# Three banks for the scores and four for the jobs between the steps, scores two steps ahead

## The chip, the cores and the metric

The kernel runs on all eight cores of one Trainium2 chip, one batch element on each core, with the weights repeated on every core. The metric is the device time in microseconds (us) of the slowest core. The cores do not talk to each other.

## What is computed

One transformer layer: cross attention over a context of 1601 rows with 16 heads, and a feed-forward part with quantised weights and activations. Per core:

```python
h = layernorm(x)                                 # 256 x 256
q = rmsnorm((h @ Wq).reshape(256, 16, 128), gq)
k = rmsnorm((ctx @ Wk).reshape(1601, 16, 128), gk)
v = (ctx @ Wv).reshape(1601, 16, 128)
attn = softmax(q @ k.T / sqrt(128))              # per head, over 1601
x = x + (attn @ v).reshape(256, 2048) @ Wo
x = x + bitlinear(layer_norm(gelu(silu(bitlinear(layernorm(x), w1, b1)))), w2, b2)
```

## The kernel before

The context is cut into `NT` = 13 tiles of 128 rows (the last has 65), the heads into `U` = 8 pairs. A step n = 13u + t is one pair u and one tile t; there are `STEPS` = 104. The keys are not formed for the scores: the turned queries go through the pair's key weights first (`qp_hi`, `qp_lo`), and scores are products with the raw context. Numbers are split in an upper and a lower bfloat16 half, so that a product is three matmuls (`product`, lines 1161 to 1163).

A step on each engine:

- TensorE writes the scores into one of `S_RING` = 4 banks (`scores`), does the jobs of the step, and adds the weighted context of an earlier step into bank 4 (`weighted`). The loop runs n from -`LAG`: `scores(n + LAG)`, the jobs of `AT[n]`, `weighted(n)`, with `LAG` = `S_RING` - 1 = 3. `scores(n)` waits for the exponentials of step n - `S_RING`.
- ScalarE (line 524) turns the scores into `p_f` in two halves; its loop does `exponentials(n)`, then `copy_o` where a pair is complete, then its part of the jobs of `AT[n - LAG]`, then a piece of the sums or roundings of the feed-forward weights.
- VectorE makes the lower half `p_lo` (`p_lower`, line 685), then does other preparations that are tied to step numbers, its part of the jobs of `AT[n - LAG]`, then adds `p_f` into `acc` (`add_up`, line 882), then up to three small operations from a list (`fill`), such as the scales of keys and queries. The steps that `f32_tiles` names (in pairs 5 to 7) have no `p_lo`: there TensorE takes `p_f` in float32.

A job is a piece of other work, kept in the table `AT` by hand: `k` (a projection of keys for their norms, squares by ScalarE), `q` (a projection of queries), `turn` (queries turned, `qT_lo` by VectorE), `wk` (through the key weights, `through_wk`), `wvo` (value and output weights multiplied, `wvo_lo` by VectorE), `den` (sums for the softmax), `out` (output of a pair, taken by VectorE). Job i writes the bank `bank_at(i)`: the first 14 take all eight banks in turn, the later ones banks 5, 6 and 7 in turn. `bank_free` makes TensorE wait until the last job in that bank has been read. Each engine takes its work strictly in the order of its loop. The feed-forward part follows when all steps are done.

Of the kernel before, what the change touches and what calls it, by code (L numbers as in the profile page):

```python
# [23 lines left out]
def xattn_ffn(nc, x, ctx, ctxT, Wq, Wk, WkT, WvT, Wo, gq, gk, w1T_in, b1, ln_g, ln_b, w2T_in, b2, out):  # L24
# [9 lines left out]
    NT = -(-SK // P)  # L34
# [12 lines left out]
    LAST = U - 1  # L47
    STEPS = U * NT
    OUTPUT_STEPS = ((0, 1), (2, 3))
    S_RING = 4  # L50
    LAG = S_RING - 1
    LO_RING = 6
    CT_TILES = 5
    CT_COLS = ((0, CT_TILES * P), (CT_TILES * P, NT * P))
    CT_CUTS = (CT_TILES, 8, NT)
    BANK_O, JOB_BANKS = 4, (5, 6, 7)
    BUSY = (18, 8, 14, 5)
    WARM_UP = 16

# [9 lines left out]
    BEFORE = [("x", 0, 0), ("x", 1, 0), ("q", 0, 0), ("q", 1, 0)] + [("k", t, g) for t, g in k_all[:5]]  # L69
# [48 lines left out]
    def bank_at(i):  # L118


        return i % 8 if i < len(BEFORE) else JOB_BANKS[i % 3]

    def last_in(b, i):


        return max((k for k in range(i) if bank_at(k) == b), default=None)
# [18 lines left out]

        return () if u < 5 else (3, 6, 9) if u == 5 else (4, 9)

    O_AT = NT + 2

    ACC_TILES = NT - 1  # L150

# [1 line left out]
    with es:  # L153
# [89 lines left out]
        def rows_of(t):  # L243
            return REST if t == NT - 1 else P
# [190 lines left out]
        def _(act):  # L435
# [8 lines left out]
            def square(i):  # L444
                job = JOBS[i]
                kind, t, g = job
                n = square_no(job)
                src = bank[:, bank_at(i), :]
                act.wait_ge(projected, n + 1)
                if kind == "q" and g:  # L450
                    if t == 0:
                        act.wait_ge(q_turned, 2 * g)
                    copy(qf[:, t, :], src).then_inc(q_copied, 1)
                if job in BY_VECTOR:
                    m = vector_no(job)
                    if m >= SQ_RING:
                        act.wait_ge(reduced, m - SQ_RING + 1)
                    act.activation(sq[:, m % SQ_RING, :], src, ACT.Square).then_inc(squared, 1)
                else:
                    sums = n2k[:, g, 4 * t:4 * t + 4] if kind == "k" else n2q[:, g, 4 * t:4 * t + 4]  # L460
                    if n >= 2:
                        act.wait_ge(squared, n - 1)
                    for j in range(4):
                        h = slice(j * D, (j + 1) * D)
                        ins = act.activation(squares_out[:, n % 2, h], src[:, h], ACT.Square, accum_out=sums[:, j:j + 1])  # L465
                        if kind == "q" and g == 0 and j == 1:
                            ins.then_inc(q_half_squared, 1)
                            copy(qf[:, t, :], src).then_inc(q_copied, 1)
                    ins.then_inc(squared, 1)

            def x_upper(i, t):
                act.wait_ge(xln_turned, t + 1)
                copy(xlnT_hi[:, :, t * P:(t + 1) * P], bank[:, bank_at(i), 0:KC * P].rearrange("p (k q) -> p k q", k=KC)).then_inc(xT_hi_made, 1)
# [36 lines left out]
            def exponentials(u, t):  # L510

                rows, s = rows_of(t), (u * NT + t) % S_RING
                if u % 2 == 0 and t == 0:
                    act.wait_ge(rk_made, u // 2 + 2 if u else 1)
                elif u == 0 and t == K_PART:
                    act.wait_ge(rk_made, 2)
                act.wait_ge(scored, u * NT + t + 1)
                if u:
                    act.wait_ge(pv_done, (u - 1) * NT + t + 1)
                    act.wait_ge(added, adds(u - 1, t))  # L520
                g, at = u // 2, 4 * t + u % 2 * 2
                for j in range(2):
                    q = slice(j * SQ, (j + 1) * SQ)
                    e = act.activation(p_f[0:rows, t, q], bank[0:rows, s, q], ACT.Exp,  # L524
                                       scale=rk[0:rows, g, at + j:at + j + 1], bias=guard[0:rows])
                e.then_inc(expd, 1)

            def copy_o(u):
                act.wait_ge(pv_done, (u + 1) * NT)
                if u >= 2:  # L530
                    act.wait_ge(out_done, 2 * (u - 1))
                for q in (slice(0, SQ), slice(SQ, W)) if u == LAST else (slice(0, W),):
                    copy(o_f[:, u % 2, q], bank[:, BANK_O, q]).then_inc(o_copied, 1)
# [92 lines left out]
            for n in range(STEPS + LAG):  # L626
                if n < STEPS:
                    exponentials(n // NT, n % NT)
                if n >= O_AT and (n - O_AT) % NT == 0:
                    copy_o((n - O_AT) // NT)  # L630
                for _ in AT.get(n - LAG, ()):
# [29 lines left out]
        def _(dve):  # L661
# [22 lines left out]
            def lower(dst, src, hi, made):  # L684
                dve.tensor_tensor(dst, src, hi, ALU.subtract).then_inc(made, 1)  # L685
# [202 lines left out]
            def o_lower(u):  # L888
                for i, q in enumerate((slice(0, SQ), slice(SQ, W)) if u == LAST else (slice(0, W),)):
                    dve.wait_ge(o_copied, u + 1 + i)  # L890
                    lower(o_lo[:, u % 2, q], o_f[:, u % 2, q], o_hi[:, u % 2, q], o_split)
# [195 lines left out]
            for n in range(STEPS + LAG):  # L1087
# [11 lines left out]
                if n == 5:  # L1099
                    c_upper(C_CUT, NT)  # L1100
                    dve.wait_ge(c_hi_made, 2)
                    lower(c_lo[:, C_CUT:NT, :], ctx_f[:, C_CUT:NT, :], c_hi[:, C_CUT:NT, :], c_split)
                if n >= O_AT and (n - O_AT) % NT == 0:
                    o_lower((n - O_AT) // NT)
                for _ in AT.get(n - LAG, ()):
# [52 lines left out]
        def _(pe):  # L1158
# [137 lines left out]
            def scores(n):  # L1296
                u, t = n // NT, n % NT
                rows, s = rows_of(t), n % S_RING
                if n >= S_RING:
                    pe.wait_ge(expd, n - S_RING + 1)  # L1300
                else:
# [154 lines left out]
```

## Time and profile before

| | us |
|---|---|
| median of 3 runs | 268.56 |
| lowest and highest run | 268.39, 271.29 |
| profiled execution | 267.85 |
| its span (slowest core; cores from 263.8) | 266.1 |
| TensorE busy (share of the span) | 240.5 (90%) |
| VectorE busy | 226.7 (85%) |
| ScalarE busy | 216.0 (81%) |
| GpSimd busy | 9.1 (3%) |

The span runs from the first to the last instruction of the slowest core, and the profiled execution's own time is 1.75 us more. The steps lie from 24.7 us to about 230 us of the span. PE is TensorE, PEld its weight load, DVE VectorE, ACT ScalarE. Matmuls are pipelined and their ends are modelled, so that the rows of matmuls that follow one another overlap.

### The profile page before, as it was taken

To read this page: it belongs to the slowest core of one execution; us is meant where nothing else is said; L and a number is where in the kernel's file an instruction comes from. 1 tells how busy PE (TensorE), PEld (TensorE's weight loads), DVE (VectorE), ACT (ScalarE), POOL (GpSimd) and SP (SyncE) were. 2 spreads that over 40 slices of the span, in tenths; PEclk is the share of its full clock that TensorE was granted. 3 is DMA by queue.
4 is the path that set the end of the run, shared out by engine and by line. 5 is a ranking of instruction groups with operands and counts; after the bars stand their busy time and mean duration, and the time that the engine had idled before them with its cause. 6 is when DMAs were issued, how large, how long until landed. Compare 5 with 4: busy or idle time off the path is not lost.

```text
span 266.1 us, 4338 instructions; the slowest of 8 cores (263.8 to 266.1 us)
## 1 busy us (share of the span) xinstructions
PE 240.5 (90%) x1214; PEld 116.8 (44%) x1214; DVE 226.7 (85%) x523; ACT 216.0 (81%) x756; POOL 9.1 (3%) x19
## 2 busy tenths in 40 slices
PE   8597999998999999998999999999999999984193
PEld 2243434444454454444454454455554445431041
DVE  3469599999898678798797899999999988899895
ACT  2297999999879998999779878899799996617763
POOL 2211500000000000000000000000000000000000
PEclk9999999999999999999999999999999999999779
DMA  6999970000000000000000004900000000000001
GB/s 126 289 209 331 293 229 18 2 0 0 2 2 0 0 1 2 0 1 4 0 0 2 1 0 124 340 12 0 0 4 1 0 2 0 0 0 1 0 2 39
DMA packets 5609, 13.58 MB, mean 51 GB/s; under 512 B 399, under 2 KB 2642, under 8 KB 5074
## 3 DMA queue, kind: packets, MB, share of 16 engines
q1 hardware_dynamic: 5582, 13.31, 17.4%
q8 instruction: 10, 0.16, 0.2%
q14 instruction: 13, 0.11, 0.1%
q10 hardware_dynamic: 4, 0.00, 0.0%
HBM read 13.04 MB, written 0.26 MB: 50 GB/s over the span
## 4 chain that ended last, share of the span: by engine, by line
PE 54%; DVE 18%; ACT 16%; issue 6%; DMA 3%; POOL 1%; DVEq 0%; SPq 0%; ACTq 0%; POOLq 0%
PE bank L1161 16%; PE bank L1163 16%; PE bank L1162 15%; ACT squares_out L465 8%; ACT p_f L524 5%; DMA wq_all<-in_Wq 3%; DVE acc L882 3%; PE bank L1323 2%; DVE p_lo L685 2%; PE bank L1249 1%; DVE p_f L1015 1%; DVE f_am L1017 1%; PE bank L1204 1%; DVE p_f L984 1%; DVE p_f L977 1%
## 5 line engine op out<-in xcount | busy, mean ns | idle before, releaser
L524 ACT ACTIVATE p_f<-bank,g_both,rk 128x256 f32<-128x256 f32 (+1 forms) x208 | 108.6, 598 | 18.9 <-PE bank L1163 17.7
L685 DVE TENSOR_TENSOR p_lo<-p_f 128x512 bf16<-128x512 f32 (+1 forms) x97 | 67.6, 698 | 16.0 <-ACT p_f L524 15.0
L465 ACT ACTIVATE squares_out<-bank 128x128 bf16<-128x128 f32 x224 | 60.9, 337 | 1.1 <-PE bank L1204 1.0
L882 DVE TENSOR_TENSOR acc<-acc,p_f 128x512 f32<-128x512 f32 (+1 forms) x88 | 59.9, 681 | 0.9
L465 ACT ACTIVATION_READ_ACCUMULATOR squares_out<-bank 128x1 f32 x224 | 54.6, 270 | 0.0
L1161 PE MATMUL bank<-qp_hi,cT_hi 128*128 128x512 bf16 (+1 forms) x104 | 39.3, 377 | 0.8 <-DVE qp_lo L685 0.8
L1163 PE MATMUL bank<-qp_hi,cT_lo 128*128 128x512 bf16 (+1 forms) x104 | 39.3, 378 | 0.0
L1162 PE MATMUL bank<-qp_lo,cT_hi 128*128 128x512 bf16 (+1 forms) x104 | 39.3, 378 | 0.0
L1161 PE MATMUL bank<-p_f,c_hi 128*128 128x512 bf16 (+1 forms) x97 | 37.6, 388 | 0.7 <-ACT o_f L437 0.5
L1163 PE MATMUL bank<-p_f,c_lo 128*128 128x512 bf16 (+1 forms) x97 | 37.6, 387 | 0.0
L1162 PE MATMUL bank<-p_lo,c_hi 128*128 128x512 bf16 (+1 forms) x97 | 36.6, 377 | 0.0
L1161 PE MATMUL bank<-wk_f,cT_hi 128*128 128x512 bf16 x52 | 20.2, 389 | 3.2 <-DVE wvo_lo L685 1.3
L1163 PE MATMUL bank<-wk_f,cT_lo 128*128 128x512 bf16 x52 | 20.1, 386 | 0.0
L1162 PE MATMUL bank<-wk_lo,cT_hi 128*128 128x512 bf16 x52 | 19.6, 377 | 0.0
L1371 PE MATMUL bank<-zeros,identb 128*128 128x512 bf16 x45 | 12.5, 436 | 7.8 <-DVEq L1016 7.8
L1162 PEld LDWEIGHTS bank<-qp_lo,cT_hi 128*128 128x128 bf16 (+1 forms) x104 | 10.1, 97 | 14.5 <-issue 2.0
L1161 PEld LDWEIGHTS bank<-qp_hi,cT_hi 128*128 128x128 bf16 (+1 forms) x104 | 10.1, 97 | 14.3 <-issue 1.4
L1163 PEld LDWEIGHTS bank<-qp_hi,cT_lo 128*128 128x128 bf16 (+1 forms) x104 | 10.1, 97 | 12.3
L1163 PEld LDWEIGHTS bank<-p_f,c_lo 128*128 128x128 bf16 (+1 forms) x97 | 9.3, 96 | 12.6
L906 DVE SCALAR_TENSOR_TENSOR x_res<-bank,rec,x_res 128x256 f32<-128x256 f32 x32 | 13.9, 476 | 0.6 <-PE bank L1163 0.5
L1161 PEld LDWEIGHTS bank<-p_f,c_hi 128*128 128x128 bf16 (+1 forms) x97 | 9.4, 97 | 10.3 <-ACT o_f L437 1.4
L1162 PEld LDWEIGHTS bank<-p_lo,c_hi 128*128 128x128 bf16 (+1 forms) x97 | 9.4, 97 | 9.0 <-issue 0.3
(188 smaller groups left out, 345.7 us busy)
## 6 DMA issues: line engine op xcount, KB each, us to landing
wq_all<-in_Wq SPq DMA_DIRECT2D x4, 512.0 KB, 13.5
wo_f<-in_Wo SPq DMA_DIRECT2D x1, 2048.0 KB, 17.6
wk_f<-in_Wk SPq DMA_DIRECT2D x4, 256.0 KB, 10.6
wvT<-in_WvT SPq DMA_DIRECT2D x1, 1024.0 KB, 14.8
wq_all<-in_w1T SPq DMA_DIRECT2D x1, 1024.0 KB, 7.1
wq_all<-in_w2T SPq DMA_DIRECT2D x1, 1024.0 KB, 10.1
ctx_f<-in_ctx SPq DMA_DIRECT2D x1, 768.0 KB
wkT_f<-in_WkT SPq DMA_DIRECT2D x1, 768.0 KB, 12.2
```

What stands on the lines that cost most here:

```text
L465: ins = act.activation(squares_out[:, n % 2, h], src[:, h], ACT.Square, accum_out=sums[:, j:j + 1])
L524: e = act.activation(p_f[0:rows, t, q], bank[0:rows, s, q], ACT.Exp, scale=rk[0:rows, g, at + j:at + j + 1], bias=guard[0:rows])
L685: dve.tensor_tensor(dst, src, hi, ALU.subtract).then_inc(made, 1)
L882: dve.tensor_tensor(acc[0:rows, u % 2, :], a, p_f[0:rows, t, :], ALU.add).then_inc(added, 1)
L906: ins = dve.scalar_tensor_tensor(out=x_res[:, c % QT, :], in0=bank[:, bank_at(i), j * DIM:(j + 1) * DIM], scalar=rec[:, u % 2, c:c + 1], i ...
L977: dve.scalar_tensor_tensor(out=f_a[:, t, cols], in0=bank[:, UP_BANK[t][c], :], scalar=f_s1[:, t:t + 1], in1=b1_bc[:, cols], op0=ALU.mult, ...
L984: dve.scalar_tensor_tensor(out=f_b[:, t, cols], in0=f_b[:, t, cols], scalar=1.0, in1=f_a[:, t, cols], op0=ALU.add, op1=ALU.mult).then_inc( ...
L1161: pe.matmul(dst, a_hi, b_hi, start=start, stop=False)
L1162: pe.matmul(dst, a_hi, b_lo, start=False, stop=False)
L1163: return pe.matmul(dst, a_lo, b_hi, start=False, stop=stop)
L1323: last = pe.matmul(dst, ctx_f[0:rows, t, :], p_f[0:rows, t, :], start=start, stop=stop)
L1371: pe.matmul(bank[:, b, :], identb[:], zeros[:], start=True, stop=True)
```

## The change

The scores take three banks instead of four (0, 1, 2), and so `LAG` is 2 instead of 3: TensorE writes the scores two steps ahead, and ScalarE and VectorE do their parts of a step's jobs two steps on. Bank 3 goes to the jobs, which now take four banks in turn. `O_AT`, the step at which a pair's result is copied out, was `NT + 2` = 15 and is `NT + LAG - 1` = 14, the same place against the last weighted sum of the pair. Through `LAG` the table changes as well: the five projections of the first group of keys that stood in steps -3, -2 and -1 stand in steps -2, -1 and 0, and `ROUND_AT` goes from 80 to 79.

```diff
-    S_RING = 4
+    S_RING = 3
     LAG = S_RING - 1
 ...
-    BANK_O, JOB_BANKS = 4, (5, 6, 7)
+    BANK_O, JOB_BANKS = 4, (5, 6, 7, 3)
 ...
     def bank_at(i):
-        return i % 8 if i < len(BEFORE) else JOB_BANKS[i % 3]
+        return i % 8 if i < len(BEFORE) else JOB_BANKS[i % 4]
 ...
-    O_AT = NT + 2
+    O_AT = NT + LAG - 1
```

## Rows read from the trace of the kernel before

**Rows 1.** Busy time by stretch: stretch, length, PE, PEld, DVE, ACT, POOL, PEclk, DMA, GB/s.

```profile
24.70:68.70 44.00, 42.13 (x203) 19.39 (x203) 38.67 (x85) 42.40 (x209) 4.46 (x3) 1.00 0.31 99
...
140.00:176.00 36.00, 35.79 (x187) 17.62 (x186) 32.47 (x71) 29.78 (x89) 0.00 (x0) 1.00 0.26 89
176.00:220.00 44.00, 43.52 (x229) 22.27 (x228) 41.20 (x75) 41.46 (x78) 0.00 (x0) 1.00 0.00 1
```

**Rows 2.** Timeline of PE: start, us, what, [idle before <-releaser]; gaps between the steps.

```profile
36.93 0.40 PE L1161 MATMUL bank<-wk_f,cT_hi 128*128 128x512 bf16 x1 [0.40 <-DVE qT_lo L850]
...
61.08 0.40 PE L1161 MATMUL bank<-wk_f,cT_hi 128*128 128x512 bf16 x1 [1.32 <-DVE wvo_lo L685]
...
124.75 0.40 PE L1161 MATMUL bank<-wk_f,cT_hi 128*128 128x512 bf16 x1 [0.76 <-ACT squares_out L465]
...
126.52 0.38 PE L1163 MATMUL bank<-qp_hi,cT_lo 128*128 128x512 bf16 x1
127.05 0.40 PE L1161 MATMUL bank<-wk_f,cT_hi 128*128 128x512 bf16 x1
```

**Rows 3.** Timeline of all engines: step 98 from its scores to its weighted sum.

```profile
218.77 0.38 PE L1161 MATMUL bank<-qp_hi,cT_hi 128*128 128x512 bf16 x1
...
219.62 1.02 ACT L524 ACTIVATE p_f<-bank,g_both,rk 128x256 f32<-128x256 f32 x2 [0.29 <-PE bank L1163]
...
220.67 0.69 DVE L685 TENSOR_TENSOR p_lo<-p_f 128x512 bf16<-128x512 f32 x1
...
224.86 0.39 PE L1161 MATMUL bank<-p_f,c_hi 128*128 128x512 bf16 x1
```

**Rows 4.** Timeline of all engines: steps 14 and 52, split and weighted sum.

```profile
59.74 0.68 DVE L685 TENSOR_TENSOR p_lo<-p_f 128x512 bf16<-128x512 f32 x1
60.34 0.68 DVE L685 TENSOR_TENSOR wvo_lo<-bank,wvo_hi 128x512 bf16<-128x512 f32 x1
...
64.41 0.39 PE L1161 MATMUL bank<-p_f,c_hi 128*128 128x512 bf16 x1
...
142.83 0.69 DVE L685 TENSOR_TENSOR p_lo<-p_f 128x512 bf16<-128x512 f32 x1
...
147.66 0.40 PE L1161 MATMUL bank<-p_f,c_hi 128*128 128x512 bf16 x1
```

**Rows 5.** Timeline of all engines: splits of steps 55 to 57, weighted sum of 57.

```profile
149.58 0.69 DVE L685 TENSOR_TENSOR p_lo<-p_f 128x512 bf16<-128x512 f32 x1
...
151.41 0.68 DVE L685 TENSOR_TENSOR p_lo<-p_f 128x512 bf16<-128x512 f32 x1
...
154.36 0.68 DVE L685 TENSOR_TENSOR p_lo<-p_f 128x512 bf16<-128x512 f32 x1
...
155.10 0.40 PE L1161 MATMUL bank<-p_f,c_hi 128*128 128x512 bf16 x1
```

**Rows 6.** Timeline of all engines: normalised queries, split and weighted sum of step 66.

```profile
170.36 1.29 DVE L827 TENSOR_TENSOR qf<-qf,rq 128x512 f32<-128x512 f32 x2 [0.21 <-DVEq L801]
...
171.57 0.69 DVE L685 TENSOR_TENSOR p_lo<-p_f 128x512 bf16<-128x512 f32 x1
...
172.31 0.40 PE L1161 MATMUL bank<-p_f,c_hi 128*128 128x512 bf16 x1 [0.17 <-DVE p_lo L685]
```

**Rows 7.** Timeline of all engines: last scores, last split, last weighted sums (steps 100 to 103).

```profile
226.84 0.38 PE L1161 MATMUL bank<-qp_hi,cT_hi 128*65 128x512 bf16 x1
...
227.49 1.02 PE L1323 MATMUL bank<-p_f,ctx_f 128*128 128x512 f32 x2
...
228.35 0.39 PE L1161 MATMUL bank<-p_f,c_hi 128*128 128x512 bf16 x1
...
228.74 0.69 DVE L685 TENSOR_TENSOR p_lo<-p_f 65x512 bf16<-65x512 f32 x1
229.01 0.39 PE L1161 MATMUL bank<-p_f,c_hi 128*128 128x512 bf16 x1
...
229.68 0.39 PE L1161 MATMUL bank<-p_f,c_hi 65*128 65x512 bf16 x1
```

**Rows 8.** Groups of instructions by line and shape: rounding of the weights.

```profile
L554 ACT ACTIVATE wq_all<-wq_all,round_up,w_inv 128x1024 f32<-128x1024 f32 x4 | 5.0, 1260 | 0.0
```

## The prediction

> **What bounds the kernel now.** I write S(n) for the scores of step n, W(n) for its weighted sum, exp(n) and p_lo(n) for what ScalarE and VectorE do between the two. First I read the busy time by stretch: from 24.7 us, where the steps begin, TensorE (first busy figure) is busy nearly all the time, 42.13 of 44 us, 35.79 of 36 and 43.52 of 44 [rows 1]. So a change inside the steps pays only where it takes away or adds an idle moment of TensorE; its amount of work stays what it was. VectorE is the close second: 32.47 of 36 us in the stretch from 140 to 176, 41.20 of 44 in the next [rows 1]. ScalarE is third, with 41.46 of 44 in the last of them.
>
> Second I read, over the same stretch, what TensorE waits for (the view of waits), and looked up the few places in its timeline [rows 2]. A row's end is modelled: 512 columns are drawn 0.38 to 0.39 us long but the next starts 0.22 us later, so the true gap is the bracket and 0.17 more. This gives 0.57 us at 36.9, 1.49 at 61.1 and 0.92 at 124.8; at 127.05 there is no bracket, but the start before is 126.52, so the gap is 0.31, and the same pattern stands once more at 68.7. Sum: 3.6 us. Behind each waits all that TensorE has in order: the rest of that job, then W(n) and the next S.
>
> Third I read one step from S to W, step 98 [rows 3]: S starts at 218.77, exp at 219.62, p_lo ends at 220.67 + 0.69 = 221.36, W starts at 224.86. The chain needs 2.6 us where nothing is in front of it; 6.1 us lie between the starts, so 3.5 us are slack. With a lookahead of two, one step of it goes. The shortest step is one S and one W: 0.65 us (226.84 to 227.49) and 0.66 us (228.35 to 229.01) [rows 7], so 1.3 us; a projection makes it 2.0 us.
>
> **Part 1: four banks for the jobs.** A job now waits for the reader of the fourth job before it, not the third. All five gaps are of this kind: each is a projection of keys that waits for its bank. At 61.1 (second projection of step 13) the third job before is `wvo` of step 11, and VectorE makes `wvo_lo` only after p_lo(14) [rows 4], for it takes the jobs of step 11 after the split of step 14. With four banks this projection needs that of step 10, whose squares are long done; the next one needs `wvo_lo`, which now comes before p_lo(14), since job results are taken two steps on, not three. Both parts help. At 124.8 (step 41) the squares of step 40 are needed, with four banks those of step 39. At 36.9, 68.7 and 127.05 the job three back is a turn, whose `qT_lo` comes three steps on; with four banks a projection before it is needed. At 36.9 the turn is taken earlier as well, but then the ten scale operations of VectorE end later and stand in front of p_lo(3), so W(3) waits about 0.2 us: 0.4 of 0.57 is left. Sum: 0.4 + 1.5 + 0.9 + 0.6 = 3.4 us gained. Bounds: 0, if ScalarE or VectorE, busy 42.40 and 38.67 of 44 us in the first stretch [rows 1], is what sets the pace there; 3.6, all gaps. I take 3.4, since W has 3 us or more of slack after the gaps of 61 and 125, so a gap closed is not at once another.
>
> The Trainium skill, "Perfetto Trace Analysis", section Optimizing Tensor Performance, says that independent groups of matmuls should rotate through different banks, so that the clearing of one lies beside the next one's matmuls. These gaps agree with it, and read alone it would speak for this change: about 3.4 us off.
>
> **Part 2: three banks for the scores.** S(n) waits for exp(n-3) where it waited for exp(n-4). TensorE has then already run W(n-3), which needs exp(n-3) itself: this wait is always over, and costs 0. Nor can it gain: the wait for exp(n-4) was over in the same way.
>
> **Part 3: the lookahead.** Before p_lo(n) VectorE must now do the jobs up to n-3, not n-4, and S(n) comes one S and one W (or one whole step) later. Where the slack was over 2 us nothing happens. It is 3 us or more in each of the 39 steps from 14 to 52: 64.41 - 60.42 = 4.0 us in the first, 147.66 - 143.52 = 4.1 in the last [rows 4]. So I cost them at 0.
>
> Steps 52 to 66 are the place where it hurts, since VectorE is the bound there. It has no idle moment from p_lo(55) at 149.58 on, and at step 57 the slack is 0.06 us: p_lo(57) ends at 154.36 + 0.68 = 155.04, W(57) starts at 155.10 [rows 5]. What starts this busy row is p_lo(55), released by exp(55). With S one step later, p_lo(54) stands at 149.58 and p_lo(55) at 151.41, where p_lo(56) stood: one step later by 1.83 us. The scale operations of the last group of keys move one step forward with their job and are done 0.2 us sooner, so p_lo(57) ends near 156.7 and W(57) starts 1.65 us late. Then the query projection of step 59 is 1.65 us late, its squares too, and the scales and the two normalisations (1.29 us for both, at 170.36 [rows 6]), which lay between p_lo(65) and p_lo(66), now lie in front of p_lo(65). Adding VectorE's operations up at their own pace (0.60 us each), p_lo(65) ends near 174.2; W(65) follows, and W(66), at 172.31 before with a slack of under 0.1 us, comes near 175.6. Loss: 3.3 us. Bounds: 1.2 us, if only one S and one W have to be made up and the rest goes into slack; 4.5 us, if both delays add in full (1.83 twice) with a step of 0.9 us for one more `wvo`. I take 3.3.
>
> Steps 67 to 98: slack is 0.7 to 4.5 us there, and VectorE's row goes on without a break. Once W(66) has waited, both are again in step, and only a job's operations come earlier: at most 0.8 us out of a slack that is larger in nearly every step. I take 0; the bound above is rival 2.
>
> The end: S(103) now stands behind W(100), not W(99). W(100) runs in float32 and takes 0.86 us (227.49 to 228.35, the start of W(101)). All behind S(103) moves by this: p_lo(103) ends at 229.43 before [rows 7], W(103) started at 229.68 with 0.25 us to spare. The other W's are one S (0.65 us) nearer, as that S is paid earlier: W(103) would arrive at 229.03 and waits for 230.29 + 0.05. Loss: 230.35 - 229.68 = 0.7 us. Bounds: 0.4 and 0.9.
>
> The feed-forward part and all before 24.7 us are unchanged: the same banks for the first 14 jobs, the same order. The weight sums and roundings keep their step numbers or move by one.
>
> **Sum.** -3.4 + 0 + 3.3 + 0 + 0.7 = +0.6 us. The profiled execution took 267.85 us (span 266.1 and 1.75 around it), so 268.4 us by its own time; the median of the runs is 268.56, 0.7 higher, which makes 269.2. I say 269.0 us, between the two and nearer to the median, in which the result is told.
>
> **Rivals.**
> 1. The gain alone. The delay at step 57 is absorbed, as exp(55) could start sooner than I think (ScalarE was held up by squares in front of it), and only the end loses: 268.56 - 3.4 + 0.7 = 265.9 us. For it: the gaps are plain, and their cause is a bank. Against it: the slack of 0.06 us at W(57) [rows 5] and of under 0.1 at W(66) [rows 6]. The Trainium skill's rule on rotating banks ("Perfetto Trace Analysis", Optimizing Tensor Performance) would have this result. 12 in 100.
> 2. Slower: ScalarE's weight rounding becomes the bound. From 193 to 216 us pieces of 1.26 us lie between the exponentials, four of them [rows 8] and four signs of about that length. With three steps of lookahead W has a slack of 1.5 to 3.4 us behind them; one step of 1.3 less leaves 0.2 to 2.1. It decides where ScalarE, with less in hand, starts an exponential behind a piece that it started ahead of one before: a middling slack of 0.85 us leaves 1.2 - 0.85 = 0.35 us uncovered, eight times 0.35 makes 2.8, and the sum of 0.6 and 2.8 gives 272.0 us. Against it: VectorE skips its split in the float32 steps, and so gives back 0.6 us in every fifth. 13 in 100.
> 3. The closed gaps come back: ScalarE and VectorE are so busy from 26 to 68 us that W waits in their place. Then the gain is 1.5 and the sum +2.5: 271.1 us. 7 in 100.
>
> **Chances.** Forecast 68 in 100, with 267.2 to 270.8 as its own range. The range for 8 in 10 goes from 266.3 to 271.4, cutting off about half of rivals 1 and 2. About 1% (2.7 us) is what a measurement of this kernel tells from no change: faster than 265.9 has 0.08, slower than 271.2 has 0.14, and 0.78 lies between.
>
> **What would show it.** Right: the waits of TensorE for `wvo_lo`, squares and `qT_lo` are gone; in their place stand waits for p_lo near steps 57 and 65, 1.3 to 1.7 us each, and one of about 0.7 at step 103; W(18) comes some 2.3 us earlier than one S less ahead of it would make it. Wrong on the loss: no wait for p_lo in the row of busy VectorE. Wrong on the gain: waits of W for p_lo before 130 us. Rival 2: waits for p_lo or exp from 193 to 216 us.

## The result, and the profile after

The changed kernel took 270.03 us (median of 20 runs, 268.81 to 275.46), the kernel before 268.91 us beside it (20 runs). The ratio is 1.0059, with an interval of 1.0041 to 1.0078: slower by some 1.6 us, and inside the 1% that was called "same". Ratios and their intervals, here and below, go by the executions in the faster of two states that the chip shows, medians by all. The profiled execution took 271.27 us, its span 269.5 us on core 4.

How long a core needs before its first scores differs from core to core in code that the change leaves alone: S(0) starts at 22.2 to 27.0 us here, at 22.6 to 24.7 in the trace of before. So stretches are compared from S(0) to the first of the matmuls that only keep TensorE busy (line 1371), behind the last output of the steps. In this text that is "the stretch of the steps". Timeline of PE of the changed kernel, core 4, its two ends, the waits between them that are named below, and the sums for the softmax:

```profile
27.00 0.39 PE L1161 MATMUL bank<-qp_hi,cT_hi 128*128 128x512 bf16 x1 [0.84 <-DVE qp_lo L685]
...
39.10 0.40 PE L1161 MATMUL bank<-p_f,c_hi 128*128 128x512 bf16 x1 [0.29 <-DVE p_lo L685]
...
62.10 0.39 PE L1161 MATMUL bank<-p_f,c_hi 128*128 128x512 bf16 x1 [0.17 <-DVE p_lo L685]
...
233.09 0.40 PE L1161 MATMUL bank<-p_f,c_hi 65*128 65x512 bf16 x1 [0.50 <-DVE p_lo L685]
...
234.42 0.18 PE L1259 MATMUL bank<-onesb,acc 128*128 128x1 bf16 x1 [0.49 <-DVE acc_lo L685]
...
236.40 0.81 PE L1371 MATMUL bank<-zeros,identb 128*128 128x512 bf16 x3
```

236.40 - 27.00 = 209.40 us here. The trace of core 4 lacks the record of the first matmul of line 1371 (17 stand there, 18 on core 5), so 0.22 us of this belong to that matmul, and the stretch took 209.18 us. Read from the rows in the same way, the stretch took 208.0 to 208.2 us on the eight cores before, and takes 209.1 to 209.4 us on cores 4 to 7 now, 209.5 to 210.4 on cores 0 to 3. In each profile of a kernel with two steps ahead two cores lack this record, here 2 and 4: their stretch reads 0.2 us too long, below as well (0.4 us where the clock is at half). What follows the stretch takes 33.3 to 33.5 us before and 32.6 to 33.3 after.

Busy time by stretch on core 4, for the same distances from S(0) as the stretches of [rows 1] (columns as there):

```profile
26.97:70.97 44.00, 43.27 (x208) 20.31 (x213) 38.54 (x86) 42.54 (x211) 4.47 (x3) 1.00 0.28 100
142.27:178.27 36.00, 32.65 (x164) 15.40 (x167) 32.14 (x70) 26.19 (x76) 0.00 (x0) 1.00 0.27 89
178.27:222.27 44.00, 43.59 (x226) 22.46 (x229) 39.49 (x72) 41.96 (x79) 0.00 (x0) 1.00 0.00 1
```

In the first stretch TensorE is busy 1.1 us more than in [rows 1]: the gaps were filled. In the second it is busy 3.1 us less: they came back there, in another form. The third is nearly as it was. (The trace of core 4 lacks 23 matmul records; on core 5, which has them, the three figures are 43.55, 32.95 and 43.84 us.)

What TensorE waits for on core 4 from 26 to 236 us (engine, line, what it waits for: us in all, times, longest):

```profile
PE bank L1161 <- DVE p_lo L685: 4.2, 9, 1.3
PE bank L1161 <- DVE qp_lo L685: 0.8, 1, 0.8
PE bank L1259 <- DVE acc_lo L685: 0.5, 1, 0.5
```

The waits for `wvo_lo`, squares and `qT_lo`, which made the gaps of [rows 2], are gone. Nine waits for `p_lo` stand in their place, where before there was one, of 0.17 us [rows 6]. The two large ones, in the timeline of all engines of core 4:

```profile
150.85 0.40 PE L1161 MATMUL bank<-p_f,c_hi 128*128 128x512 bf16 x1 [0.17 <-DVE p_lo L685]
...
152.53 1.22 DVE L836 TENSOR_TENSOR wq_lo<-wq_all 128x1024 bf16<-128x1024 f32 x1
...
154.76 0.69 DVE L685 TENSOR_TENSOR p_lo<-p_f 128x512 bf16<-128x512 f32 x1 [0.21 <-DVE rk L728]
...
155.51 0.40 PE L1161 MATMUL bank<-p_f,c_hi 128*128 128x512 bf16 x1 [1.20 <-DVE p_lo L685]
...
168.13 0.40 PE L1161 MATMUL bank<-p_f,c_hi 128*128 128x512 bf16 x1 [0.20 <-DVE p_lo L685]
...
171.38 1.29 DVE L827 TENSOR_TENSOR qf<-qf,rq 128x512 f32<-128x512 f32 x2 [0.21 <-DVEq L801]
172.60 1.29 DVE L685 TENSOR_TENSOR p_lo<-p_f 128x512 bf16<-128x512 f32 x2
173.40 0.10 PEld L1161 LDWEIGHTS bank<-p_f,c_hi 128*128 128x128 bf16 x1 [1.62 <-issue]
173.43 0.39 PE L1161 MATMUL bank<-p_f,c_hi 128*128 128x512 bf16 x1 [1.25 <-DVE p_lo L685]
```

W(57), at 155.51, stands behind p_lo(57), which follows the lower half of the query weights (`wq_lo`, 1.22 us, made by VectorE as one of its preparations in step 56) and the key scales (`rk`). W(65), at 173.43, stands behind p_lo(65), which follows the normalised queries (1.29 us), as [rows 6] let expect.

The budget of core 4, with 0.17 us added to a bracket as in the prediction: of the 3.6 us of gaps 0.46 and 0.34 remain at W(3) and W(13), so 2.8 are gained. From step 55 to 66 the waits are 0.34, 1.37, 0.17 (a gap too short for a bracket), 0.37, 0.37 and 1.42, so 4.0 us, of which 0.34 stood at W(66) before: 3.7 lost. Near the end W(91) waited 0.65 us in the kernel before for the copy of a pair's output, and does not any more; W(94) waits 0.34 us instead, and W(103) 0.67. In the timelines of PE, the first row from core 2 of the kernel before, the second from core 4 now:

```profile
213.95 0.40 PE L1161 MATMUL bank<-p_f,c_hi 128*128 128x512 bf16 x1 [0.48 <-ACT o_f L437]
...
220.20 0.40 PE L1161 MATMUL bank<-p_f,c_hi 128*128 128x512 bf16 x1 [0.17 <-DVE p_lo L685]
```

Before, ScalarE made this copy behind a piece of weight rounding of 1.26 us; now that piece follows the copy. The sum is -2.8 + 3.7 - 0.65 + 0.34 + 0.67 = +1.3 us, and 209.18 less the 208.04 of before's core 2 is 1.14 us. Cores 5 to 7 come to 209.1 or 209.2 us as well.

### The profile page after: what moved, and what is told of

Its sections match the earlier page's. It is cut to its first block, busy times and chain, and to the rows that moved or that the text cites. A ratio compares the mean times of both kernels' runs of the same rounds, so it can differ in the third digit from the quotient of the medians.

```text
span 269.5 us, 4315 instructions; the slowest of 8 cores (264.6 to 269.5 us)
## 1 busy us (share of the span) xinstructions
PE 241.2 (90%) x1191; PEld 116.7 (43%) x1214; DVE 226.7 (84%) x523; ACT 215.7 (80%) x756; POOL 9.1 (3%) x19
## 4 chain that ended last, share of the span: by engine, by line
PE 50%; DVE 22%; ACT 13%; issue 8%; DMA 4%; POOL 1%; DVEq 1%; SPq 0%; ACTq 0%; POOLq 0%
PE bank L1162 14%; PE bank L1163 14%; PE bank L1161 14%; ACT squares_out L465 5%; DVE acc L882 5%; ACT p_f L524 5%; DMA wq_all<-in_Wq 4%; DVE p_lo L685 2%; PE bank L1323 2%; PE bank L1249 1%; PE bank L1204 1%; DVE x_res L906 1%; PE bank L1230 1%; DVE p_f L1015 1%; PE bank L1200 1%
## 5 line engine op out<-in xcount | busy, mean ns | idle before, releaser
L524 ACT ACTIVATE p_f<-bank,g_both,rk 128x256 f32<-128x256 f32 (+1 forms) x208 | 109.7, 613 | 20.6 <-PE bank L1163 18.8
L465 ACT ACTIVATE squares_out<-bank 128x128 bf16<-128x128 f32 x224 | 61.9, 360 | 1.7 <-PE bank L1204 1.5
L465 ACT ACTIVATION_READ_ACCUMULATOR squares_out<-bank 128x1 f32 x224 | 55.9, 293 | 0.0
L1162 PE MATMUL bank<-qp_lo,cT_hi 128*128 128x512 bf16 (+1 forms) x102 | 38.5, 378 | 0.1
L1161 PE MATMUL bank<-p_f,c_hi 128*128 128x512 bf16 (+1 forms) x88 | 34.2, 389 | 4.3 <-DVE p_lo L685 4.2
L1163 PE MATMUL bank<-wk_f,cT_lo 128*128 128x512 bf16 x50 | 19.3, 386 | 0.1
L1161 PE MATMUL bank<-wk_f,cT_hi 128*128 128x512 bf16 x48 | 18.6, 388 | 0.3 <-ACT squares_out L465 0.3
```

Source lines behind the costliest of these rows:

```text
L1161: pe.matmul(dst, a_hi, b_hi, start=start, stop=False)
L1162: pe.matmul(dst, a_hi, b_lo, start=False, stop=False)
L1163: return pe.matmul(dst, a_lo, b_hi, start=False, stop=stop)
```

## The experiments

Median of the runs, ratio to the kernel before with its interval, and the stretch of the steps over the eight cores of the profiled execution:

| kernel | score banks, steps ahead, job banks | us | ratio | stretch, us |
|---|---|---|---|---|
| before | 4, 3, 3 | 268.91 | 1 | 208.0 to 208.2 |
| changed | 3, 2, 4 | 270.03 | 1.0059 (1.0041 to 1.0078) | 209.1 to 210.4 |
| two_ahead_three_banks | 3, 2, 3 | 276.19 | 1.0238 (1.0173 to 1.0304) | 213.2 to 216.2 |
| three_ahead_four_banks | 3, 3, 4 | 265.18 | 0.9840 (0.9785 to 0.9895) | 204.5 to 204.6 |
| two_ahead_five_banks | 2, 2, 5 | 270.35 | 1.0089 (1.0053 to 1.0126) | 209.2 to 210.4 |
| after_again | 3, 2, 4 | 271.81 | 1.0140 (1.0079 to 1.0201) | 209.1 to 210.6 |
| after_wq_lo_early | 3, 2, 4 | 269.02 | 1.0018 (0.9983 to 1.0052) | 208.0 to 208.6 |
| three_ahead_four_banks_wq_lo_early | 3, 3, 4 | 264.93 | 0.9868 (0.9807 to 0.9928) | 204.5 to 204.6 |
| after_last_scores_early | 3, 2, 4 | 270.31 | 1.0064 (1.0028 to 1.0099) | 208.8 to 209.1 |
| after_wq_lo_and_last_early | 3, 2, 4 | 269.18 | 1.0014 (0.9977 to 1.0050) | 207.7 to 208.0 |
| after_busy_end_2 | 3, 2, 4 | 270.76 | 1.0013 (0.9970 to 1.0056) | 209.1 to 209.4 |

Each ratio is taken against the kernel before on the same chip (268.91, 269.44, 268.32 and 268.96 us in the four series of runs). The changed kernel's own ratio came out at 1.006 once and at 1.014 once (1.004 to 1.008 expected). So differences of under 1% between kernels are read from the stretch, and the medians only confirm them.

### One part alone: the lookahead without the bank

```diff
 (against the changed kernel)
-    BANK_O, JOB_BANKS = 4, (5, 6, 7, 3)
+    BANK_O, JOB_BANKS = 4, (5, 6, 7)
-        return i % 8 if i < len(BEFORE) else JOB_BANKS[i % 4]
+        return i % 8 if i < len(BEFORE) else JOB_BANKS[i % 3]
```

> The lookahead alone: scores in three banks and two steps ahead as in the changed kernel, but the jobs keep banks 5, 6 and 7 in turn (bank 3 is left idle). Theory: the fourth job bank closes most of the gap at 61 us, and the two-step lookahead makes the waits of step 57 and step 65 and of the end. So the waits for p_lo of the changed kernel (4 us in all) stay, a wait for wvo_lo of about 1.5 us comes back near step 13, and the time is about 1.5 us over the changed kernel: ratio to the kernel before 1.011 (1.007 to 1.015). Rival (taking the job results a step earlier closes the gaps, the bank does nothing): the same as the changed kernel, 1.006, and no wait for wvo_lo.

Measured: 1.0238. What TensorE waits for (core 1), and behind it, from the timeline of PE of the same core, the longest wait and some of the matmuls that follow it:

```profile
PE bank L1161 <- DVE p_lo L685: 3.2, 6, 1.2
PE bank L1161 <- DVE wvo_lo L685: 1.9, 1, 1.9
PE bank L1161 <- ACT squares_out L465: 1.0, 2, 0.7
...
PE bank L1161 <- DVE qT_lo L850: 0.4, 1, 0.4
```

```profile
61.65 0.40 PE L1161 MATMUL bank<-wk_f,cT_hi 128*128 128x512 bf16 x1 [1.92 <-DVE wvo_lo L685]
...
63.54 0.63 PE L1161 MATMUL bank<-qp_hi,cT_hi 128*128 128x512 bf16 x1
63.97 0.63 PE L1162 MATMUL bank<-qp_lo,cT_hi 128*128 128x512 bf16 x1
...
67.30 0.38 PE L1161 MATMUL bank<-qp_hi,cT_hi 128*128 128x512 bf16 x1
67.52 0.38 PE L1162 MATMUL bank<-qp_lo,cT_hi 128*128 128x512 bf16 x1
```

The waits for banks are back, and the one for `wvo_lo` is 1.92 + 0.17 = 2.09 us long where it was 1.49 [rows 2]. The timeline of VectorE on the same core shows why it is longer:

```profile
59.71 0.68 DVE L685 TENSOR_TENSOR p_lo<-p_f 128x512 bf16<-128x512 f32 x1
60.31 0.68 DVE L832 TENSOR_TENSOR wk_lo<-wk_f 128x512 bf16<-128x512 f32 x1
60.91 0.68 DVE L685 TENSOR_TENSOR wvo_lo<-bank,wvo_hi 128x512 bf16<-128x512 f32 x1
```

`wk_lo`, a preparation tied to step 13, stands between p_lo(13) and `wvo_lo` and takes 0.60 us. In the kernel before, it had been made at 57.55 us, a step ahead of `wvo_lo`, which came straight behind p_lo(14) [rows 4]: the results of jobs moved one step forward, this preparation did not.

Of the gaps of [rows 2] only the first, 0.57 us, is gone, and a wait of 0.43 us for squares stands 6.7 us ahead of it instead. On core 7, whose clock stays up, the waits for banks are 4.3 us in all, where they were 3.6. So the shorter lookahead takes nothing off the gaps; the fourth bank does that alone. And the waits for `p_lo` from step 55 on are there as in the changed kernel, so the bank does not make them.

The expectation missed: it counted the wait for `wvo_lo` alone, while all the others but one came back, and core 7 takes 213.2 us, 4.1 more than with the change. On other cores there is one more reason: behind the long wait the matmuls of 512 columns follow one another at 0.43 us instead of 0.22, for about 3.4 us. The granted clock was at the lower of its levels there (1.2 GHz) on six of the eight cores.

### The other part alone: the bank without the shorter lookahead

```diff
 (against the changed kernel)
-    LAG = S_RING - 1
+    LAG = S_RING
```

> The bank alone: four job banks and three score banks, but scores three steps ahead as before (LAG = S_RING, so that S(n+3) waits for exp(n) just ahead of W(n)). Theory: the gaps at 37, 61, 69, 125 and 127 us go (3.4 us), nothing of the loss is there since S comes at its old place; S does not wait, for in the kernel before exp(n) ends 1 us or more ahead of the start of S(n+3) wherever I looked. So 265.5 us where before is 268.9: ratio 0.988 (0.985 to 0.992). Rival 1 (a three-bank ring of scores holds TensorE up): S waits for exp, the gain is eaten, ratio 0.995 to 1.005. Rival 2 (gaps closed come back as waits of W, since ScalarE and VectorE set the pace to 68 us): waits for p_lo before 70 us, ratio above 0.994.

Measured: 0.984 (0.985 to 0.992 expected), 265.18 us against 269.44 for the kernel before beside it. What TensorE waits for (core 4):

```profile
PE bank L1161 <- DVE qp_lo L685: 0.8, 1, 0.8
PE bank L1161 <- ACT o_f L437: 0.5, 1, 0.5
PE bank L1259 <- DVE acc_lo L685: 0.3, 1, 0.3
PE bank L1161 <- DVE o_lo L685: 0.3, 1, 0.3
PE bank L1161 <- DVE p_lo L685: 0.2, 1, 0.2
```

All gaps of [rows 2] are gone, no wait for `p_lo` has come in their place (the one of 0.2 us is that of W(66), as before), and the stretch is 204.5 to 204.6 us on all eight cores: 3.5 us less than before, 4.6 to 5.8 less than with the change. No scores wait for exponentials either: three banks carry three steps of lookahead. S(n + 3) stands just ahead of W(n) in this loop and waits for exp(n), which W(n) needs as well and which is over by then. This is the version that beats both.

### Five job banks

```diff
 (against the changed kernel)
-    S_RING = 3
-    LAG = S_RING - 1
+    S_RING = 2
+    LAG = S_RING
-    BANK_O, JOB_BANKS = 4, (5, 6, 7, 3)
+    BANK_O, JOB_BANKS = 4, (7, 2, 3, 5, 6)
-        ... JOB_BANKS[i % 4]
+        ... JOB_BANKS[i % 5]
```

> Scores two steps ahead as in the changed kernel, but with two banks for the scores instead of three, and five for the jobs between the steps instead of four. Theory (the lookahead alone makes the loss at steps 57, 65 and 103, and four job banks have closed all gaps that banks make): the waits for p_lo stay at about 4 us in all, no wait for wvo_lo, squares or qT_lo comes back, scores do not wait for exponentials, and the ratio is 1.006 (1.002 to 1.010), as with the changed kernel. Rival (S(n) now waits for exp(n-2), which two banks no longer hide): waits of scores for exponentials, and a ratio over 1.01.

> The changed kernel itself once more, on the same chip as the two others, so that their times can be compared with it: a ratio of 1.004 to 1.008, waits for p_lo of 4 us, and the granted clock at half for some 3.4 us at the end of the steps on a part of the cores.

Measured: 1.0089, and 1.0140 for the changed kernel beside it. Waits of TensorE with five job banks (core 6):

```profile
PE bank L1161 <- DVE p_lo L685: 3.5, 6, 1.2
PE bank L1161 <- DVE qp_lo L685: 0.8, 1, 0.8
PE bank L1259 <- DVE acc_lo L685: 0.5, 1, 0.5
```

The same kinds of waits, and a stretch of 209.2 to 209.6 us on six cores. One wait of scores for exponentials is there, too short for this view: S(5) starts 0.48 us behind the matmul ahead of it on core 4, where 0.22 is usual.

```profile
32.01 0.39 PE L1163 MATMUL bank<-p_f,c_lo 128*128 128x512 bf16 x1
...
32.49 0.39 PE L1161 MATMUL bank<-qp_hi,cT_hi 128*128 128x512 bf16 x1
```

These 0.26 us (up to 0.32 on other cores) come back at once, as W(3) waits 0.17 us instead of 0.44 to 0.47. With two steps of lookahead neither a fifth job bank nor the loss of a third score bank changes the time: the lookahead sets it.

### What delays p_lo(57)

```diff
 (against the changed kernel: the step of the last wq_lo, 56, becomes 50)
-    B - 22
+    B - 22 if g == 2 else B - 28
```

> The changed kernel, but VectorE makes the lower half of the last group of query weights (1.13 us) in step 50, where it has idle moments of 0.6 us in each step, and not in step 56, inside its busy row. Theory (VectorE's busy row from step 54 on is the bound): the wait at W(57), 1.4 us in the changed kernel, falls to about 0.2 us, and the whole row behind ends about 1.1 us earlier; ratio to the kernel before 1.002 (0.999 to 1.004), where the changed kernel is 1.006. Rival (the waits come from S and ScalarE being late, not from VectorE's sum of work): the wait at W(57) stays over 1 us and the time is that of the changed kernel.

> Four job banks, three score banks, scores three steps ahead, and the lower half of the query weights in step 50. Theory: as three_ahead_four_banks, but the last gap of VectorE's busy row (0.33 us at W(66) in the kernel before) goes too: 0.3 us less than three_ahead_four_banks, ratio 0.987 (0.983 to 0.991). If the row of VectorE is not the bound with three steps of lookahead: the same as three_ahead_four_banks.

Measured: the waits of the changed kernel for `p_lo` fall to 2.8 us. Core 4:

```profile
PE bank L1161 <- DVE p_lo L685: 2.8, 7, 1.3
```

The wait at W(57) falls from 1.37 to 0.23 us, the 1.4 us at W(65) stay, and the stretch falls from 209.1 to 208.0 us on most cores: the price of this one operation, which had room six steps earlier. With three steps of lookahead the same move changes nothing (204.53 for 204.56 us, medians of the eight cores). There my expectation had a gain too, in its first branch, which missed: the 0.34 us at W(66) stay, so with that much lookahead VectorE's row is not held up by `wq_lo`.

### The end, and the clock

In the changed kernel the stretch is longer on cores 0 to 3 than on the others, and the table by stretch shows why. Busy time from 230 to 240 us, cores 0 and 4; PEclk, the granted clock, is the figure behind the five busy times:

```profile
core 0: us, PE busy (x) PEld busy (x) DVE busy (x) ACT busy (x) POOL busy (x), PEclk, DMA share, GB/s
230.00:240.00 10.00, 8.90 (x40) 4.22 (x41) 8.98 (x44) 3.18 (x6) 0.00 (x0) 0.83 0.00 1
...
core 4: us, PE busy (x) PEld busy (x) DVE busy (x) ACT busy (x) POOL busy (x), PEclk, DMA share, GB/s
230.00:240.00 10.00, 8.87 (x51) 4.25 (x50) 8.99 (x27) 3.98 (x8) 0.00 (x0) 1.00 0.00 0
```

Cores 0 to 3 all show 0.83: about 3.4 us at half of the full clock. On core 0 it falls at about 231 us, behind the waits of 0.67 us at W(103), 0.66 us at the sums for the softmax and 0.23 us at the output. Three experiments on this end:

```diff
 (after_busy_end, after_busy_end_2: dummy matmuls ahead of the two waits)
+                if n == STEPS - 1:
+                    pe.wait_ge(out_taken, 2 * LAST)
+                    keep_busy(3, BUSY_BANK[0])
                 if n >= 0:
                     weighted(n)
+            keep_busy(3, BUSY_BANK[0])
             for i in range(i, len(JOBS)):
                 do_job(i)
 (after_last_scores_early: S(103) ahead of W(100))
-                if n + LAG < STEPS:
+                if n + LAG < STEPS - 1:
                     scores(n + LAG)
+                if n + LAG == STEPS - 2:
+                    scores(STEPS - 1)
```

> The changed kernel with six matmuls more at its end that nothing uses, three ahead of the last weighted sum and three ahead of the last job of the sums for the softmax, so that TensorE is not idle while it waits for the last split and for the last sum. Theory (in the profile of the changed kernel the granted clock falls to half at 231 to 234 us on cores 0 to 3, because TensorE waits 0.67 us twice just before): the clock stays at 1.0 through the steps on all cores, the stretch from S(0) to the feed-forward part takes 209.1 to 209.5 us on every core (209.5 to 210.4 on cores 0 to 3 of the changed kernel), and the time is 0.3 to 0.9 us less than that of the changed kernel, ratio near 1.003. Rival (the clock falls for what the whole step section did before, not for these waits): about half of the cores fall to half the clock all the same, ratio 1.006. In either case the waits themselves remain, since they are for VectorE.

> The changed kernel with six matmuls more in the waits of its end, as in after_busy_end, where six cores of the profiled execution were slower through all of the steps, so that its time could not be read. Theory (the clock falls to half at the end because TensorE waits there): no core falls to half before the feed-forward part, and from S(0) to it every core takes 209.1 to 209.5 us; ratio 1.003 to 1.006. Rival: the clock falls on two to four cores all the same, which then take 209.5 to 210.6 us.

> The changed kernel with the scores of step 103 moved one step forward, ahead of W(100), which takes 0.86 us in float32: only the end of the steps is undone. Theory (the end loses because S(103) stands behind W(100)): S(103) and exp(103) come earlier, p_lo(103) then follows exp(102) by 1.06 + 0.72 us and ends 0.44 us earlier, the gap at W(103) falls from 0.67 us to about 0.2, the waits at steps 57 and 65 stay at 1.36 and 1.20, and the stretch from S(0) to the feed-forward part takes 208.5 to 208.9 us where the clock stays up (209.1 to 209.4 in the changed kernel). Time 0.4 us less than the changed kernel, ratio 1.004 (1.001 to 1.008). With smaller gaps at the end the granted clock should fall on fewer cores than 4, 2 and 2 of 8, as seen with the changed kernel twice and with five job banks once. Rival (the end waits for VectorE's sums whatever S(103) does): the time moves on to the sums for the softmax, the stretch stays at 209.1.

> The changed kernel with both repairs: wq_lo of the last group made in step 50, and the scores of step 103 ahead of W(100). Theory (each repair takes away its own wait, and they add up): the stretch from S(0) to the feed-forward part falls from 209.15 us by 1.15 and 0.45 to 207.5 us (before 208.03), the gap at W(57) and most of the one at W(103) are gone, the one at W(65) stays at 1.2; ratio 0.998 (0.995 to 1.002). Rival (the waits move on): 208.0 us and a ratio of 1.002 as with the first repair alone.

The time of after_busy_end (1.0116, 1.0062 to 1.0169) can't be read: six cores of its profile took 213.0 to 213.2 us for the stretch, five of them at a granted clock of 0.95 all through it. Its other two cores took 209.1 and 209.4 us. In after_busy_end_2 the stretch is 209.1 to 209.2 us on six cores, and 209.3 and 209.4 on the two that lack a record. In neither does a core fall to half before the feed-forward part.

Where TensorE waits with nothing to do there, 12 of 40 cores fall: four and two in the two profiles of the changed kernel, two with five job banks, one in after_wq_lo_early, three in two_ahead_three_banks. That is at least one in each of five profiles, and none in the two with dummy matmuls, nor in the two below with S(103) ahead of W(100). So the idle moments at the end are very likely what brings the fall about, though one profile proves little: were each core to fall by chance in 12 cases of 40, the eight of after_busy_end_2 would stay up in 6 of 100 profiles. What decides which cores fall is open. The time shows it hardly: core 5 of the changed kernel, at the full clock, needs 242.4 us from S(0) to the end of its span, cores 0 to 3 need 242.4 to 243.4.

With S(103) ahead of W(100), timeline of all engines, core 4:

```profile
226.86 0.68 DVE L685 TENSOR_TENSOR p_lo<-p_f 65x512 bf16<-65x512 f32 x1
...
227.59 0.40 PE L1161 MATMUL bank<-p_f,c_hi 65*128 65x512 bf16 x1 [0.20 <-DVE p_lo L685]
```

The wait at W(103) falls from 0.67 to 0.37 us (0.2 expected), and the stretch to 208.8 to 209.1 us on all cores. The sums for the softmax wait 0.66 us as in the changed kernel, so that job waits for VectorE and not for W(103). With both repairs the stretch is 207.7 to 208.0 us (207.5 expected), a little below that of the kernel before: the repairs add up, and the wait at W(65), 1.4 us, is the longest that is left. No core falls to half in either. The intervals of the medians (1.0064 and 1.0014) are too wide to tell a repair of 0.3 us at the end.

## Why the prediction was right, and where it was not

The median, 270.03 us, lies in the forecast's own range (267.2 to 270.8), and the verdict "within 1%" holds. The sum said +0.6 us, and the steps gave +1.1 where the clock stayed up, up to +2.4 where it fell at their end. Against the forecast, 0.6 us less was gained, 0.4 more was lost in the row of busy VectorE, and 0.3 was gained at W(91) and W(94), which had no term. So the sum came near because its parts did; but one reason in it was wrong, and the 0.3 us without a term brought it nearer by luck.

- **Part 1, the fourth bank: direction right, size 3.4 against 2.8 us, one reason wrong.** The gaps closed as said. At W(3) the wait for p_lo(3) is 0.46 us, not 0.2, and one of 0.34 us at W(13) was not foreseen: "a gap closed is not at once another" missed that one, where p_lo(13) now stands behind the normalised queries (1.29 us at 60.05, core 4), as at W(65). So W(18) comes 2.4 us earlier against S(0), 0.65 of them for the S less ahead of it: 1.7 us, where 2.3 was forecast. The step that failed is "Both parts help": that the jobs are taken two steps on, not three, was to bring `wvo_lo` in time. Alone it made that wait longer, 2.09 us. The order of the loops explains why it can't help: TensorE issues S(n + `LAG`) and then the jobs of `AT[n]`, and VectorE makes p_lo(n + `LAG`) and then takes the jobs of `AT[n]`. Both sides move together with `LAG`; only W moves against them, one step closer to its split. The wait became 0.6 us longer because `wk_lo`, tied to a step number, stayed in its place and so came to stand in front of `wvo_lo`.
- **Part 2, three banks for the scores at no cost: right.** No profile with three banks for the scores shows scores that wait for exponentials; with two, S(5) waits some 0.3 us, at no cost to the whole.
- **Part 3, steps 14 to 52 at no cost: right.** No wait for `p_lo` there but the small one at W(13), at the edge.
- **Part 3, steps 52 to 66: right in place and cause.** 3.3 us were forecast, 3.7 measured on core 4: 1.71 us by W(57) (1.65 forecast) and 2.3 more by W(65), less the 0.34 that stood at W(66). W(57) and W(65) wait where it was said; the small waits at W(55) and W(62) to W(64) were not named.
- **Part 3, the end: 0.7 forecast, 0.67 measured at W(103).** The steps ahead of it were put at nothing, but W(91) lost a wait of 0.65 us and W(94) got one of 0.34. Not foreseen either: on some cores the clock falls just behind it.
- **Rival 1** (265.9 us) is false for this change, since the slack of 0.06 us at W(57) was real. But 265.2 us is what the bank gives once the lookahead stays. The rule of the Trainium skill on rotating banks ("Perfetto Trace Analysis", Optimizing Tensor Performance) agrees with both runs of one part: three job banks have the waits, four have none. It would have gone wrong here only because the change paid for the bank with lookahead.
- **Rival 2** is false: in the third stretch one wait of 0.34 us, and TensorE busy 43.59 of 44 us.
- **Rival 3** is false as a whole; 0.8 of the 3.6 us came back as it said, at W(3) and W(13).

So the expected gain was there, and was given back 90 us later: the change joined two edits of opposite sign, -3.5 us (the bank) and +4.6 us (the lookahead, from 204.5 to 209.1). The second is more than 3.7 and 0.67 us together, for it includes the 0.8 us at W(3) and W(13), less the 0.3 at W(91) and W(94). With three job banks the lookahead costs more, 5.2 us (from 208.0 to 213.2 on core 7), so the two edits do not simply add up.

## What to carry to other kernels

The number of banks in a ring and the number of steps that one runs ahead are two settings, even where the code derives one from the other: price each by itself, and where a profile shows a wait for a bank, look for a bank that can be had without giving up lookahead. The price of a step of lookahead is read where the slack between the last preparation and its use is near zero (here 0.06 us), and here it was paid twice in the busy row of the engine behind, at W(57) and at W(65). Work that is tied to a step number does not move with the lookahead, and can come to stand in front of what does, as `wk_lo` did. One long operation in such a row (1.22 us) could here be made six steps earlier, which took back 1.1 us.

## What the hardware showed that was not expected

TensorE's granted clock fell to half (1.2 GHz) for about 3.4 us in the middle of nearly full work: behind one wait of 2.09 us on six of eight cores, and behind waits of 0.67, 0.66 and 0.23 us within 2 us on four of eight, in the same program at the same place. Single waits of 1.49 us in the kernel before [rows 2] and of 1.37 and 1.42 us in the changed one did it on none. The Trainium skill, "TensorE: Matmul & The Clock Gate", section "A second HAM failure mode: psum-queue depth-cycling", reports a kernel in which frequent short idle moments between groups of matmuls made the clock change back and forth; here three short waits came before one fall, on a part of the cores, which fits it as far as it goes. What decides between a core that falls and one that doesn't is not settled here.
